# Recurrence loop: output products of two steps in eight 64x32 tiles of TensorE

## What was changed

The outputs of steps j-1 and j are computed in one block behind the second half of the odd step. Each output matmul now has 32 columns of weights instead of 64; the even and the odd step go to different columns, so that a pair has eight 64x32 tiles. `cy` has half the width, and the rows of `yb` are in two pieces for each `y`, stored with four transfers instead of two. The prepared inputs (`hdp`) are stored in another order of the batches in odd steps, with 12 transfers of half the size instead of 6 per batch, and 8 steps are loaded with 9 transfers instead of 15. The last 16 steps are no longer a separate copy of the loop's body: the loop runs 32 times, and computes arguments and decays of two pairs past the end.

```diff
-                    for c, part in enumerate((0, 1, 2, 0, 1, 0)):
-                        sp.dma_start(d["hdp"][1:, f % 2, c, bass.ds(h * 2 + f // 2, 1), :].rearrange("(q p) a e -> p (q a) e", p=P),
-                                     hparts[:, r, part, :].rearrange("p (q e) -> p q e", e=DI)).then_inc(stored, 16)
+                    for odd in range(2):
+                        place = h * 2 + f // 2 if odd else h + f // 2 * 2
+                        for c, part in enumerate((0, 1, 2, 0, 1, 0)):
+                            rows_out = d["hdp"][1:, f % 2, c, bass.ds(place, 1), :].rearrange("(q p o) a e -> o p (q a) e", p=P // 2, o=2)
+                            sp.dma_start(rows_out[odd], hparts[odd::2, r, part, :].rearrange("p (q e) -> p q e", e=DI)).then_inc(stored, 16)
...
-                    for term in range(2):
-                        lo = 64 * x + 12 * term
-                        steps = d["hdp"][bass.ds(u0 + term, CH)]
-                        sp.dma_start(mv[lo:lo + 12, slot, 0::2, :, :].rearrange("r u o e -> r u (o e)"),
-                                     steps[0::2, :, :, 2 * x:2 * x + 2, :].rearrange("u k c o e -> (k c) u (o e)")).then_inc(mv_loaded[slot], 16)
-                        for o in range(2):
-                            sp.dma_start(mv[lo:lo + 12, slot, 1::2, o, :],
-                                         steps[1::2, :, :, 2 * o + x, :].rearrange("u k c e -> (k c) u e")).then_inc(mv_loaded[slot], 16)
+                    lo = 64 * x
+                    sp.dma_start(mv[lo:lo + 12, slot, :, :, :].rearrange("r u o e -> r u (o e)"),
+                                 d["hdp"][bass.ds(u0, CH), :, :, 2 * x:2 * x + 2, :].rearrange("u k c o e -> (k c) u (o e)")).then_inc(mv_loaded[slot], 16)
+                    for o in range(2):
+                        sp.dma_start(mv[lo + 12:lo + 24, slot, :, o, :],
+                                     d["hdp"][bass.ds(u0 + 1, CH), :, :, 2 * o + x, :].rearrange("u k c e -> (k c) u e")).then_inc(mv_loaded[slot], 16)
...
-            def output(i, j):
+            def outputs(i, j):
...
-                for y in range(2):
-                    for x in range(2):
-                        ins = nc.tensor.matmul(ys[64 * y:64 * y + 64, x, 0:DI], cy[64 * x:64 * x + 64, slot, y, 64 * v:64 * v + 64],
-                                               aq[64 * x:64 * x + 64, j % 4, y, :], start=j == 0, stop=j == BODY - 1)
-                if v == 7:
+                for odd in range(2):
+                    for y in range(2):
+                        for x in range(2):
+                            lo, window = 64 * y + 32 * odd, 32 * (2 * w + odd)
+                            ins = nc.tensor.matmul(ys[lo:lo + 32, x, 0:DI], cy[64 * x:64 * x + 64, slot, y, window:window + 32],
+                                                   aq[64 * x:64 * x + 64, (j + odd) % 4, y, :], start=j == 0, stop=j == BODY - 2,
+                                                   skip_group_check=True)
+                if w == 3:
...
-                            if not end:
-                                inputs(i, j + 1, half)
-                                rotate(i, j, half)
+                            inputs(i, j + 1, half)
+                            rotate(i, j, half)
                             if j % 2 == 0:
-                                if more:
-                                    arguments(i, m + 2, half)
-                            else:
-                                output(i, j - 1 + half)
+                                arguments(i, m + 2, half)
+                            elif half == 1:
+                                outputs(i, j - 1)
...
-            with pe.Fori(0, NB - 1) as i:
-                body(i, False)
-            body(NB - 1, True)
+            with pe.Fori(0, NB) as i:
+                body(i)
```

More of the change, by code:

```diff
@@ L322, in _ @@
                                      lparts[:, r, c, :].rearrange("p (q e) -> p q e", e=DI)).then_inc(stored, 16)
-                    for c, part in enumerate((0, 1, 2, 0, 1, 0)):
-                        sp.dma_start(d["hdp"][1:, f % 2, c, bass.ds(h * 2 + f // 2, 1), :].rearrange("(q p) a e -> p (q a) e", p=P),
-                                     hparts[:, r, part, :].rearrange("p (q e) -> p q e", e=DI)).then_inc(stored, 16)
-                    sp.wait_ge(stored, (h * 4 + f) * 144 + 160)
+                    for odd in range(2):
[3 more added lines that the diff above has]
+                            sp.dma_start(rows_out[odd], hparts[odd::2, r, part, :].rearrange("p (q e) -> p q e", e=DI)).then_inc(stored, 16)
+                    sp.wait_ge(stored, (h * 4 + f) * 240 + 256)
                     sp.sem_inc(slot_free, 1)
-            sp.wait_ge(stored, 16 * (1 + 9 * B))
+            sp.wait_ge(stored, 16 * (1 + 15 * B))
             sp.wait_ge(kept, 16 * (1 + B))
@@ L646, in phase_scan @@
         tmp = k.sb("tmp", [P, 8, 64])
-        cy = k.sb("cy", [P, 2, 2, 8 * 66])
+        cy = k.sb("cy", [P, 2, 2, 4 * 66])
         a = k.sb("a", [P, RING_A, 2, DI])
@@ L660, in phase_scan @@
         block = ctx.enter_context(nc.Block())
-        n_arg, n_mv = 1, 14
+        n_arg, n_mv = 1, 8
         @block.sync
@@ L690, in store @@
                 for y in range(2):
-                    sp.dma_start(d["y"][bass.ds(g * BODY, BODY), :, y, :, :].rearrange("v k x e -> (v k) (x e)"),
-                                 yb[64 * y:64 * y + 2 * BODY, :, :].rearrange("r x e -> r (x e)")).then_inc(y_stored, 16)
+                    for odd in range(2):
+                        lo = 64 * y + 32 * odd
+                        steps = d["y"][bass.ds(g * BODY, BODY), :, y, :, :].rearrange("(v o) k x e -> o v k (x e)", o=2)
+                        sp.dma_start(steps[odd], yb[lo:lo + BODY, :, :].rearrange("r x e -> r (x e)")).then_inc(y_stored, 16)
             for slot in range(2):
@@ L707, in _ @@
                 store(i)
+            sp.sem_inc(arg_loaded[0], 16 * n_arg)
+            sp.sem_inc(mv_loaded[0], 16 * n_mv)
             store(NB - 1)
-            sp.wait_ge(y_stored, (NB + 1) * 32)
+            sp.wait_ge(y_stored, (NB + 1) * 64)
             sp.wait_ge(filled, NB * 16)
@@ L776, in rotate @@
                 ins.then_inc(q_ready, 1)
-            def output(i, j):
-                slot, v = j // 8 % 2, j % 8
+            def outputs(i, j):
+                slot, w = j // 8 % 2, j % 8 // 2
                 if j == 0:
@@ L784, in output, with body @@
                     pe.sem_inc(pe_passed, 1)
-                for y in range(2):
-                    for x in range(2):
-                        ins = nc.tensor.matmul(ys[64 * y:64 * y + 64, x, 0:DI], cy[64 * x:64 * x + 64, slot, y, 64 * v:64 * v + 64],
-                                               aq[64 * x:64 * x + 64, j % 4, y, :], start=j == 0, stop=j == BODY - 1)
-                if v == 7:
+                for odd in range(2):
+                    for y in range(2):
[5 more added lines that the diff above has]
+                if w == 3:
                     ins.then_inc(rot_used, 1)
-            def body(i, last):
+            def body(i):
                 for m in range(BODY // 2):
-                    more = not (last and m >= BODY // 2 - 2)
                     for j in (2 * m, 2 * m + 1):
-                        end = last and j == BODY - 1
                         if j % 8 == 0:
@@ L845, in _ @@
             act.sem_inc(y_banks, 1)
-            act.sem_inc(y_stored, 32)
+            act.sem_inc(y_stored, 64)
             act.wait_ge(picked, 1)
@@ L857, in copy_out @@
             def copy_out(i):
-                act.wait_ge(y_stored, (i + 1) * 32)
+                act.wait_ge(y_stored, (i + 1) * 64)
                 act.wait_ge(rot_used, (i + 1) * (BODY // 8))
                 nc.scalar.activation(yb[:, :, :], ys[:, :, 0:DI], ACT.Copy).then_inc(y_banks, 1)
[L862 to L866, removed]
             decay(0, 0)
             decay(0, 1)
-            with act.Fori(0, NB - 1) as i:
-                body(i, False)
-            body(NB - 1, True)
+            with act.Fori(0, NB) as i:
+                for m in range(BODY // 2):
+                    decay(i, m + 2)
+                copy_out(i)
         @block.gpsimd
@@ L890, in build @@
                 for y in range(2):
-                    places = cy[:, slot, y, :].rearrange("p (v n) -> p v n", n=66)[:, :, 16 * slot:16 * slot + 2]
-                    ins = nc.gpsimd.tensor_tensor(places, mask2[:, :].unsqueeze(1).to_broadcast([P, 8, 2]),
-                                                  over(s.c_col[:, y, t], 2), ALU.mult)
+                    for odd in range(2):
+                        lo = 32 * odd + 8 * slot
+                        places = cy[:, slot, y, :].rearrange("p (w n) -> p w n", n=66)[:, :, lo:lo + 2]
+                        now = s.c_col[:, y, t].rearrange("p (w o) -> p o w", o=2)[:, odd]
```

(1 more changed line is left out.)

## The program it belongs to

```python
def step(state, inp):
    A_t, Bb_t, B_t, x_t, C_t, c_t, s_t = inp
    state = A_t * state + Bb_t * B_t[:, None, :] * x_t[:, :, None]
    real = state[..., :half]
    imag = state[..., half:]
    state = jnp.concatenate([real * c_t - imag * s_t, real * s_t + imag * c_t], axis=-1)
    y_t = jnp.einsum('bds,bs->bd', state, C_t)
    return (state, y_t)
...
final_state, ys = jax.lax.scan(step, state0, xs)
out = jnp.swapaxes(ys, 0, 1) * z
```

## The kernel as it stood

| | before |
|---|---|
| median of 3 executions | 2183.24 us (2176.75 to 2184.35) |
| the profiled execution: its time, its span | 2190.02 us, 2188.4 us |
| mean granted TensorE clock | 0.816 |
| PE, DVE, ACT, POOL busy in the span | 1356.3, 1269.5, 776.2, 974.2 us |
| recurrence loop, first to last DVE L839 | about 397 to 1076 us |
| DVE L839 in the loop: busy, idle before it | 434.2 us, 254.5 us (225.4 for PE L774) |
| PE L787, the output products, x4096 | 321.2 us busy, 378 ns each |

### Its profile

One profiled execution on the slowest core, in us unless ns is written; L12 is line 12 of the kernel. 1 busy time (PEld: TensorE's weight loads), 2 busy tenths in 40 slices (PEclk: granted clock), 3 DMA queues, 4 the chain that ended last, 5 costly groups with the idle time before them and its releaser, 6 DMA issues. The chain is left out here.

```text
span 2188.4 us, 69676 instructions
## 1 busy us (share of the span) xinstructions
PE 1356.3 (62%) x24537; PEld 985.2 (45%) x24538; DVE 1269.5 (58%) x2588; ACT 776.2 (35%) x1140; POOL 974.2 (45%) x1226
## 2 busy tenths in 40 slices
PE   4500015799999999999524344059999986774000
PEld 2200014577777777777423232025555546664000
DVE  5585535466666666666498588866666641221333
ACT  3553412344444444444311212015555552332000
POOL 4367843455545445555124122024444433443776
PEclk9755558899999999999855576559999997997555
DMA  2054446435445334444343152222222215996222
GB/s 57 21 179 126 114 124 194 92 92 103 94 98 101 92 99 100 95 102 95 97 143 96 32 173 92 82 68 81 79 79 79 78 42 166 287 307 206 61 66 61
DMA packets 247007, 238.13 MB, mean 109 GB/s; under 512 B 31727, under 2 KB 218541, under 8 KB 246953
## 3 DMA queue, kind: packets, MB, share of 16 engines
q1 hardware_dynamic: 211321, 171.40, 28.3%
q0 software_dynamic: 21808, 53.48, 10.0%
q10 hardware_dynamic: 13824, 12.59, 1.8%
HBM read 140.48 MB, written 99.91 MB: 110 GB/s over the span
## 5 line engine op out<-in xcount | busy, mean ns | idle before, releaser
L839 DVE TENSOR_TENSOR c_aq<-c_q,c_a 128x256 f32<-128x256 f32 x1024 | 434.2, 424 | 254.5 <-PE c_q L774 225.4
L774 PE MATMUL c_q<-c_aq,c_rot 64*64 64x128 f32 x8176 | 426.8, 271 | 3.1 <-issue 3.1
L853 ACT ACTIVATE c_a<-c_args,c_half_ln 128x1024 f32<-128x1024 f32 x256 | 285.1, 1114 | 356.0 <-PE c_args L726 356.0
L787 PE MATMUL c_ys<-c_aq,c_cy 64*64 64x256 f32 x4096 | 321.2, 378 | 1.4 <-issue 1.1
L1704 DVE TENSOR_REDUCE a_top<-a_psA 128x1 f32<-128x512 f32 (+3 forms) x352 | 216.7, 639 | 108.4 <-PE a_psA L1611 103.6
L1760 ACT ACTIVATE a_pt<-a_psB 128x512 f32<-128x512 f32 (+1 forms) x352 | 188.9, 562 | 232.2 <-PE a_psB L1625 231.6
L762 PE MATMUL c_q<-s_mv,s_st 64*64 64x128 bf16 x4096 | 256.9, 221 | 10.4 <-DMA s_mv<-hdp 2.8
L774 PEld LDWEIGHTS c_q<-c_aq,c_rot 64*64 64x64 f32 x8176 | 229.3, 134 | 42.4 <-issue 5.7
L719 PE MATMUL c_args<-s_alog,c_sel 64*64 64x512 bf16 x1024 | 208.5, 384 | 11.5 <-DMA s_marg<-lnp 5.8
L726 PE MATMUL c_args<-s_marg,c_sel 56*64 56x256 bf16 x2048 | 205.1, 277 | 0.0
L885 POOL TENSOR_TENSOR c_rot<-c_eye_j,s_cos_c 128x512 f32<-128x512 f32 x64 | 66.9, 1045 | 261.6 <-PE c_ys L787 259.9
(11 more groups left out here) (307 smaller groups left out, 2843.8 us busy)
## 6 DMA issues: line engine op xcount, KB each, us to landing
qk<-q_parts SPq DMA_DIRECT2D x48, 384.0 KB, 4.0
hdp<-t_hparts SPq DMA_DIRECT2D x48, 256.0 KB
s_st<-st SPq DMA_DIRECT2D x128, 96.0 KB
s_mv<-hdp SPq DMA_DIRECT2D x256, 48.0 KB
s_mv<-hdp SPq DMA_DIRECT2D x512, 24.0 KB
rows<-s_zeros SPq DMA_DIRECT2D x32, 384.0 KB, 2.4
x_x<-rows POOLq DMA_DIRECT2D x48, 256.0 KB, 5.9
x_w<-keys_values ACTq DMA_DIRECT2D x96, 128.0 KB, 3.8
```

What stands on the lines that cost most here:

```text
L774: ins = nc.tensor.matmul(q[64 * y:64 * y + 64, half, x, 0:P], rot[64 * x:64 * x + 64, slot, v, :], aq[64 * x:64 * x + 64, j % 4, y, cols], ...
L787: ins = nc.tensor.matmul(ys[64 * y:64 * y + 64, x, 0:DI], cy[64 * x:64 * x + 64, slot, y, 64 * v:64 * v + 64], aq[64 * x:64 * x + 64, j % ...
L839: nc.vector.tensor_tensor(aq[:, j % 4, :, cols], q[:, half, :, 0:P], a[:, j % RING_A, :, cols], ALU.mult).then_inc(aq_ready, 1)
L853: ins = nc.scalar.activation(a[:, at:at + 2, :, :].rearrange("p u y e -> p u (y e)"), args[:, :, :], ACT.Tanh, bias=half_ln2[:, 0:1], scal ...
```

## On the chip

The kernel now needs 0.84% more time.

| | before | after |
|---|---|---|
| median, timed together | 2179.99 us | 2198.95 us (2195.14 to 2200.84) |
| ratio, 95% interval | | 1.0084 [1.0056, 1.0111] |
| profiled execution: its time, its span | 2190.02, 2188.4 us | 2197.59, 2196.0 us |
| recurrence loop, first to last VectorE product | 679.2 us | 690.4 us |
| 16 steps in the middle of the loop | 20.83 us | 21.38 us |

What follows compares the result with a forecast made beforehand. TensorE was taken to bound the loop, with VectorE's round trips limiting the gain. A pair falling from 2.57 to 2.36 us, times 256, gains 54 us; with about 10 us held back, 2136 us was predicted, range 2105 to 2215.

Steps and rivals of the forecast that it cites:

- the 54 us that were forecast as gain: Recurrence loop: each pair of steps 0.21 us shorter, times 256 pairs.
- TensorE sets the pace: Recurrence loop: TensorE is busy 99.13 us of 100 at full granted clock, against VectorE's 65.12.
- Eight tiles stream at once, so the two products cost 0.43 us instead of 0.86: Output block of each pair: eight half-width tiles stream together as four do now, 0.43 us instead of 0.86.
- The reserve of about 10 us: Held back from the gain for an output block that streams less cleanly with twice the tiles at once.
- The next pair begins at 2.36 us: Loop pair: block starts 0, 0.50, 1.15, 1.65, then 1.65 + 0.28 + 0.43 = 2.36 us, against 2.57 before.
- The round trip of a half limits the gain: Loop: a half waits 1.15 us for VectorE to return it; two round trips, 2.30 us, forbid much more gain.
- Fewer loads and no separate last body: a few us: Loop's start and end: shorter loading and no separate last body gain a few us, against a little work added.
- The strongest way to slower: Output block: TensorE empties when tile shape changes, 0.19 us either side, 2.74 us a pair, 44 us more, about 2227 us.
- Slower as a whole: Whole kernel: chance 0.25 for slower, 0.65 for faster by over 0.5%, 0.1 for within it.

## Review

### Why the prediction was wrong

The main cause: TensorE doesn't run ahead over a change of tile shape; it loads no weights ahead there, and the matmuls behind it start late. In the changed kernel that costs 0.12 us on the way into the output block and 0.16 us on the way out, 0.28 us in each pair of steps, 256 times 0.28 = 72 us, more than the 54 us that were forecast as gain. Added to the kernel before by itself, one tiny 64x32 matmul per pair made it 69 us slower (ratio 1.0315), while the same matmul in the loop's own 64x64 shape made it 23 us slower (1.0104). The Trainium skill, page "TensorEngine Tiling (Array Packing)", section "Key Properties", says that a change of the tiling mode, as against a change of the tile, drains the engine; the traces agree, and give it a price of 0.21 us (one small matmul between) to 0.28 us (a full block) for the way in and out. That it is the change and not the smaller tiles themselves is shown by a second block of eight 64x32 tiles behind the first: it added 0.43 us, the bare streaming time, and no further wait.

The forecast, point by point:

- **TensorE sets the pace.** Right. It was busy 99 us of 100 before; in each kernel with a longer output block, the time followed the block.
- **Eight tiles stream at once, so the two products cost 0.43 us instead of 0.86.** Right. Sixteen records end within 0.66 us, and a second such block with no new border added 0.43 us. The reserve of about 10 us for an output block that streams less cleanly was not needed for streaming.
- **The next pair begins at 2.36 us:** 1.65 us to the start of the last block, 0.28 us of inputs and rotation in it, 0.43 us of outputs. This is the step that failed. Each of its terms holds within 0.03 us, but the term for the two borders was left at nothing in the sum, without a reason, and stood only in a rival: 1.65 + 0.28 + 0.43 + 0.28 = 2.64 us, against 2.61 us in the trace. So in place of a gain of 0.21 us, an ordinary pair of steps lost 0.07 us (2.53 to 2.60).
- **The round trip of a half limits the gain:** TensorE may not start a half again before VectorE has returned it, 1.15 us later. Right in kind, and it is why there was little room. The place alone, both products behind one half in 64x64 tiles, made the kernel 38 us slower (1.0174); the same starts give 0.22 us more a pair for it, and the ordinary pairs grew by 0.22 us, two pairs of eight, in which another wait already stood, by nothing. So the account of 16 steps is: place + 1.30 us; smaller tiles eight times 0.28 - 0.43 us, - 1.20 us; the loop's return to its first step + 0.4 us; in all + 0.5 us, and + 0.55 us was measured (20.83 to 21.38). Of the tiles' saving of eight times 0.43 us, 3.4 us, 0.75 us came through.
- **The loop's return** has no term in the forecast, and is the second thing that it missed. There TensorE's own loop and wait instructions take 0.8 us; before, queued matmuls covered them, and now they begin with the output block, which is over after 0.59 us, so that the next block starts 0.85 us after it. That is 0.4 us 31 times, about 13 us. In the run with the second block of outputs, 1.02 us of work behind the same border, the wait was gone.
- **Fewer loads and no separate last body: a few us.** Right in sum. With the old output products and all else of the change the kernel took 0.9977 [0.9959, 0.9996] of the time before, 5 us less; the last 16 steps fell from 26.1 to 20.4 us, which is all of it. A gain from the fewer loads is not shown: three kernels with all the old loads began the loop as soon after their first transfer (10.4 to 10.9 us) as the one with fewer (10.6).
- **The strongest way to slower** was this mechanism, sized at 0.19 us on either side and 2227 us from the 0.62 us of an output block alone. The mechanism was right and the size too high: 0.12 and 0.16 us are 0.10 us a pair less, 26 us of the 28 us between 2227 and the measured 2199 us. That it comes so close is in part luck, as this way had no term for the loop's return (+ 13 us). Slower as a whole got a chance of 0.25. The trace of before could have been asked for more: in the second layer's attention a tile of 128*32 is followed by one of 72*128, and there the weights are loaded with their matmul and after 0.20 us without a load, where in one shape they are loaded ahead:

```profile
1623.43 0.43 PE L1644 MATMUL a_psO<-a_pt,a_vaug 128*32 128x128 f32 x8 [0.20 <-ACT a_pt L1760]
1623.78 0.10 PEld L1610 LDWEIGHTS a_psA<-a_key,a_q 72*128 72x128 bf16 x1 [0.20 <-issue]
1623.79 0.39 PE L1610 MATMUL a_psA<-a_key,a_q 72*128 72x512 bf16 x1
...
1624.29 0.10 PEld L1610 LDWEIGHTS a_psA<-a_key,a_q 72*128 72x128 bf16 x1
1624.35 0.38 PE L1610 MATMUL a_psA<-a_key,a_q 72*128 72x512 bf16 x1
```

The sum closes only at the edge of the interval: + 17.6 us for the output block (0.55 us times 32), - 5 us for the rest, 12.6 us, where the ratio says 18 us (12 to 24). About 6 us aren't accounted for; between the profiled executions of the kernels the time before the loop's first transfer differs by 4 us (379.7 to 384.0) and that behind the loop by 7 us (1110.5 to 1117.2).

### What to carry to other kernels

Count the changes of tile shape in a loop, not the tiles: two changes cost 0.2 to 0.3 us here, so a block in another shape pays only if it saves more than that at the place where TensorE sets the pace. A block that saves 0.43 us of streaming 256 times lost it again by one border in and one out, by standing behind a single half of a chain of round trips, and by being too short to cover the loop's return. Look at the pair that holds the loop's return by itself: it can be the one that differs. And read the borders that the old trace already has, in whatever stage. Before a shape is changed, put one tiny matmul of the new shape into the loop, and one of the old shape beside it as the control; the difference of the two is the price.

### What the runs showed of the hardware

- A change of tile shape shows in the rows of the weight loads: they stop being made ahead. In one shape the next block's weights were loaded 0.22 us ahead of its matmuls; across a border loads and matmuls start together, after 0.17 us (in) and 0.41 us (out) without a load. TensorE's loop and wait instructions don't run ahead over a border either: at the loop's return they take 0.8 us (611.66 to 612.43), which was hidden before the change, and is hidden behind a border by 1.02 us of output work but not by 0.59 us.
- Sixteen f32 records of 256 columns in eight 64x32 tiles ended within 0.66 us, eight records in four 64x64 tiles within 0.62 us.
- A two-column f32 matmul in the loop's own tile shape cost 0.10 us each time (two records of 0.16 and 0.19 us), though its weights were loaded ahead. Half of it falls in its own block (0.76 for 0.71 us); the other half falls in the second block of the even step (0.66 for 0.61), after rows that show the four tiles starting a few hundredths of a us apart instead of together. Whether that is the reason wasn't tested.
- A separate copy of a loop's body of 16 steps took over 5 us more than the loop's own passes (26.1 for 20.8 us), 4.6 us of it idle time of TensorE with no releaser in four places; running the loop once more didn't.
